# First batch scanned in two token halves, its front on PSUM banks of its own, scores kept in PSUM, one-hots from transposed indices

**Trace summary.** How to read it: one execution, slowest core, us unless ns; L and a number is a source line. 1 busy time by engine, 2 the same in 40 slices (tenths; PEclk the granted TensorE clock), 3 DMA queues, 4 the chain that set the end, 5 groups by cost and what they waited for, 6 DMA issues and landing times. The chain is left out here.

```text
span 431.9 us, 6830 instructions
## 1 busy us (share of the span) xinstructions
PE 344.1 (80%) x1924; PEld 271.4 (63%) x1924; DVE 357.5 (83%) x593; ACT 254.9 (59%) x647; POOL 285.2 (66%) x360
## 2 busy tenths in 40 slices
PE   1857566595785975789989998696979899999987
PEld 0644344373564754568777667475757788787885
DVE  7830299999999999899999999999999997665421
ACT  2461897558795557947865685387574873214231
POOL 1800097477568286629999674489999999626654
PEclk9996588589597795699999999799999999999999
DMA  7920101020200210000000210100100000000000
GB/s 274 367 90 12 64 31 44 24 73 4 74 26 0 68 57 26 24 26 24 27 26 2 74 26 25 49 26 26 50 26 14 13 25 2 0 22 3 3 12 14
DMA packets 12501, 19.14 MB, mean 44 GB/s; under 512 B 1072, under 2 KB 8688, under 8 KB 12208
## 3 DMA queue, kind: packets, MB, share of 16 engines
q1 hardware_dynamic: 12464, 18.71, 13.2%
HBM read 17.59 MB, written 1.11 MB: 43 GB/s over the span
## 5 line engine op out<-in xcount | busy, mean ns | idle before, releaser
L1179 POOL TENSOR_TENSOR bu<-b_rep,dtu 128x512 f32<-128x512 f32 x128 | 164.5, 1294 | 92.6 <-DVE h L1424 44.5
L984 ACT ACTIVATE decay<-dt,small 128x255 f32<-128x255 f32 (+1 forms) x320 | 122.8, 424 | 67.1 <-DVE h L1424 66.7
L1424 DVE TENSOR_TENSOR_SCAN h<-decay,bu 128x512 f32<-128x512 f32 x128 | 154.7, 1211 | 1.8 <-ACT decay L984 0.8
L629 PE MATMUL h_t<-small,h 128*128 128x128 f32 x512 | 85.1, 299 | 35.1 <-DVE acc L1435 34.0
L629 PEld LDWEIGHTS h_t<-small,h 128*128 128x128 f32 x512 | 64.4, 153 | 56.3 <-DVE h L1424 27.8
L1435 DVE SCALAR_TENSOR_TENSOR acc<-h_t,c_t,acc 128x512 f32<-128x512 f32 x120 | 87.5, 729 | 0.2
L738 PE MATMUL work<-xf_t,ffn 128*128 128x256 f32 (+1 forms) x240 | 50.1, 354 | 2.4 <-DVE x L1586 1.5
L738 PEld LDWEIGHTS work<-xf_t,ffn 128*128 128x128 f32 x240 | 39.9, 199 | 8.0 <-issue 4.0
L1213 POOL TENSOR_TENSOR aw<-hg,h 128x256 f32<-128x256 f32 (+1 forms) x60 | 37.3, 625 | 10.0 <-DVE hg L1568 7.7
L560 PE MATMUL work<-xn_t,w_in 128*128 128x256 f32 x128 | 36.0, 435 | 9.8 <-ACT xn_t L880 3.3
L1067 ACT ACTIVATE ht<-work 128x256 f32<-128x256 f32 (+1 forms) x60 | 20.1, 334 | 37.1 <-PE work L752 36.9
(11 more groups left out here) (140 smaller groups left out, 505.6 us busy)
## 6 DMA issues: line engine op xcount, KB each, us to landing
b_rep<-b_rows SPq DMA_DIRECT2D x32, 256.0 KB, 3.4
ffn<-in_ffn SPq DMA_DIRECT2D x1, 3912.0 KB, 15.3
x_t<-in_x SPq DMA_DIRECT2D x4, 256.0 KB, 3.4
w_in<-in_w_in SPq DMA_DIRECT2D x1, 1024.0 KB, 6.6
x_res<-in_x SPq DMA_DIRECT2D x4, 256.0 KB, 3.3
out<-x SPq DMA_DIRECT2D x3, 256.0 KB, 2.1
h<-in_w_x SPq DMA_DIRECT2D x1, 544.0 KB, 7.4
aw<-in_w_out SPq DMA_DIRECT2D x1, 512.0 KB, 8.4
```

The source lines that it names most:

```text
L629: last = turn(h_t[k % 2][:, c * P:c * P + P], h[:, (4 * g + c) % HRING, m * P:m * P + P], ident[:, :])
L984: last = go(bank[:, j, 1:], dt[b % 2][:, c, cols][:, 1:], ACT.Exp, scale=a_log[:, c, n + j:n + j + 1])
L1179: made = tt(into, blocks_of(b_rep[:, g % BRING, :], blocks), dtu[b % 2][:, c:c + 1, cols].to_broadcast([P, blocks, cols.stop - cols.start] ...
L1424: ve.tensor_tensor_scan(h[:, k % HRING, :], decay[k % 2][:, :], bu[:, k % 3, :], 0.0, ALU.mult, ALU.add).then_inc(s["scanned"], 1)
```

**Old kernel.**

| what | value |
|---|---|
| time, median of 3 runs | 435.57 us (433.95 to 436.37) |
| the profiled execution: its time, its span | 433.68 us, 431.9 us |
| busy share: TensorE, VectorE, ScalarE, GpSimd | 80%, 83%, 59%, 66% |
| VectorE busy in 0 to 60 us, 60 to 340 us, 340 to 432 us | 30.5, 274.6, 52.4 us |
| TensorE busy in the same stretches | 33.3, 226.2, 84.7 us |
| ScalarE busy in 60 to 140 us | 58.2 of 80 us |
| granted clock of TensorE: 20 to 80 us, 80 to 140 us, 180 to 260 us, 300 to 400 us | 0.73 to 0.83, 0.74 to 0.86, 0.97 to 1.00, 1.00 |
| decay activations (L984), shortest, median, longest | 346, 457, 497 ns (both shapes together, 128x255 and 128x127; 320 in all) |
| gate of the feed-forward part (L1568): 128x256, 128x128 | 407 ns, 286 ns |

**Reference program.**

```python
x = x + attn(layernorm(x)); x = x + xattn(ctx, ctx, mask, key_mask, layernorm(x)); x = x + ffn(layernorm(x))

# attn: 512 channels, 16 states, 128 ranks
x, z = split(W_in @ h);  x = quant(x)
u = quant(silu(causal_conv4(x) + conv_b))
dt_in, B, C = split(W_x @ u, [128, 16, 16])
dt = softplus(W_dt @ dt_in + dt_bias)
h_t = exp(dt_t * A) * h_(t-1) + (dt_t * u_t) * B_t       # per channel and state, over 256 tokens
y_t = sum over the 16 states of h_t * C_t
out = W_out @ fwht((y + D * u) * silu(z))

# xattn: q and k from ctx, 64 wide, then
scores = (qp @ kp.T) / 8 * layernorm(x);  softmax(where(mask, -inf, scores))

# ffn: top 2 of 8 by gate logits, softmax of the two as weights
h1 = x @ w1.T + 2 * x @ A1.T @ B1.T   (h3 alike);  act = silu(h1) * h3
out += weight * (act @ w2.T + 2 * act @ A2.T @ B2.T)
```

**Modification.** The segment list cuts batch 0 into two token halves, as batch 3 already was, so there are six units instead of five. The front of batch 0 uses several PSUM banks (`head`); the later fronts keep `f_ps` and `r_ps`, with z in `r_ps`. C comes out of the same projection as B, as 32 rows that are transposed (`f_cturn`), instead of a projection of its own (`f_cproj`). The tanh of the convolution's result is written over its PSUM bank, as are, in most cases, the logarithms of the softplus. Scores and probabilities stay in `r_ps`; the tile `sc` is gone. One-hots are made from transposed indices by one comparison on VectorE out of PSUM, where two comparisons for each tile, a transpose and a ScalarE copy stood. `g_one` goes from VectorE to ScalarE. TensorE begins with 13 matmuls on a blank tile. The masks are set later in the order. The tables of beats are all new.

```diff
-SEGMENTS = ((0, 0, TT), (1, 0, TT), (2, 0, TT), (3, 0, 1), (3, 1, 1))
+SEGMENTS = ((0, 0, 1), (0, 1, 1), (1, 0, TT), (2, 0, TT), (3, 0, 1), (3, 1, 1))
...
-DECAY, INPUT, LOAD_B, CARRY, TURN, WEIGH = -8, -12, -56, 12, 44, 52
+DECAY, INPUT, LOAD_B, CARRY, TURN, WEIGH = -8, -12, -56, 16, 44, 52
+WAKE = 13
...
-    "dve.setup_masks": (2,), "pool.hadamard4": (0,), "pe.hadamard_out": (1,), "act.hadamard_out": (2,),
+    "dve.setup_wx_low": (2,), "dve.setup_weights": (0,), "dve.setup_masks": (6, 6, 6, 6), "pool.hadamard4": (0,),
+    "pe.hadamard_out": (2,), "act.hadamard_out": (7,), "dve.setup_conv": (0,), "dve.setup_wx": (1,),
...
 AT_F0 = {
-    "pe.f_proj_x": (480, 481), "pe.f_turn": (480,), "pe.f_conv": (482, 482), "pe.f_proj_z": (480, 483),
-    "pe.f_xproj": (483, 483), "pe.f_cproj": (483,), "pe.f_dtproj": (483, 483), "act.f_norm": (480,),
+    "pe.f_proj_x": (480, 480), "pe.f_turn": (480,), "pe.f_conv": (481, 481), "pe.f_proj_z": (480, 481),
+    "pe.f_xproj": (482, 482), "pe.f_cturn": (484,), "pe.f_dtproj": (483, 484), "act.f_norm": (480,),
...
+        head = {"turn": (f_ps,), "x": (r_ps, ffn_ps[0]), "z": (f_ps, ffn_ps[1]), "conv": (ffn_ps[1], h_t[0]),
+                "xproj": (h_t[1],), "cturn": (h_t[0],), "dt": (r_ps, ffn_ps[0])}
+
+        def front_bank(b, stage, i=0):
+            if b == 0:
+                return head[stage][i]
+            return r_ps if stage == "z" else f_ps
...
+        def log1p(b, i):
+            return pair(front_bank(b, "dt", i)) if b == 0 or i else dt_abs[:, 0:2, :]
...
+            def wake():
+                pe.wait_ge(s["blank_set"], 1)
+                for _ in range(WAKE):
+                    mm(h_t[1][:, :], blank[:, 0:P], blank[:, :], start=True, stop=True)
...
             def f_proj_x(b, i):
-                take(f_ps, ("f_clip", 2 * b + i + 1))
-                project(f_ps, b, i).then_inc(s["f_projx"], 1)
+                bank = front_bank(b, "x", i)
+                take(bank, ("f_clip", 2 * b + i + 1))
+                project(bank, b, i).then_inc(s["f_projx"], 1)
...
-            def f_cproj(b):
-                take(f_ps, ("f_c", b + 1))
-                for a in range(TT):
-                    for k in range(CT):
-                        for part in w_x3:
-                            last = mm(f_ps[:, a * NS:a * NS + NS], u_t[b % 2][:, k, a * P:a * P + P],
-                                      part[:, k, 2 * P:2 * P + NS], start=(n == 0), stop=(n == 3 * CT - 1))
+            def f_cturn(b):
+                pe.wait_ge(s["f_b"], b + 1)
+                bank = front_bank(b, "cturn")
+                take(bank, ("f_c", b + 1))
                 for a in range(TT):
+                    last = turn(bank[:, a * 2 * NS:(a + 1) * 2 * NS], bc_t[:, a * P:a * P + P],
+                                ident[0:2 * NS, 0:2 * NS])
...
             def f_dtproj(b, i):
-                take(f_ps, ("f_pos", 2 * b + i + 1))
+                bank = front_bank(b, "dt", i)
+                take(bank, ("f_dt" if b == 0 or i else "f_pos", 2 * b + i + 1))
...
             def g_turn_hot(u):
                 for i in range(2):
                     for a in tiles:
-                        last = turn(hb[:, i, a * P:a * P + P], hot[:, i, a, :], identb[:, :])
+                        last = turn(pair(f_ps, i)[:, a * P:a * P + P],
+                                    topf[:, a, i:i + 1].to_broadcast([P, P]), ident[:, :])
...
             def f_vtanh(b, i):
                 act.wait_ge(s["f_conv"], 2 * b + i + 1)
-                go(th[:, 2 * i:2 * i + 2, :], v[:, 2 * i:2 * i + 2, :], ACT.Tanh, scale=QS).then_inc(s["f_vtanh"], 1)
+                go(pair(front_bank(b, "conv", i)), v[:, 2 * i:2 * i + 2, :], ACT.Tanh, scale=QS).then_inc(s["f_vtanh"], 1)
...
             def f_silu(b, i):
-                stt(out=o, in0=th[:, 2 * i:2 * i + 2, :], scalar=1.0, in1=o, op0=ALU.add,
+                stt(out=o, in0=pair(front_bank(b, "conv", i)), scalar=1.0, in1=o, op0=ALU.add,
...
             def a_probs(u):
-                    last = go(sc[:, a, :], sc[:, a, :], ACT.Exp, bias=a_nm[:, a:a + 1],
+                    last = go(pair(r_ps, a), pair(r_ps, a), ACT.Exp, bias=a_nm[:, a:a + 1],
...
             def a_gate(u):
-                    last = stt(out=sc[:, a, :], in0=x1[:, a, :], scalar=a_mv[:, a, 0:1], in1=pair(r_ps, a),
+                    last = stt(out=pair(r_ps, a), in0=x1[:, a, :], scalar=a_mv[:, a, 0:1], in1=pair(r_ps, a),
...
             def g_exp(u):
                 go(g_ex[:, part], g_d[:, part], ACT.Exp).then_inc(s["g_exp"], 1)
+                go(g_one[:, part], g_ex[:, part], ACT.Identity, bias=two[:, 0:1], scale=2.0).then_inc(s["g_one"], 1)
...
             def g_hot(u):
-                after(mark(ve.tensor_copy(topf[:, part, :], topi[:, part, :])))
-                for i in range(2):
-                    for a in tiles:
-                        last = ts(hot[:, i, a, :], rank_expert[:, :], topf[:, a, i:i + 1], None, ALU.is_equal)
-                last.then_inc(s["g_hot"], 1)
+                ve.tensor_copy(topf[:, part, :], topi[:, part, :]).then_inc(s["g_topf"], 1)
+
+            def g_hcopy(u):
+                ts(hot_t[:, :, cols], pair(f_ps)[:, :, cols], rank_col[:, 0:1], None,
+                   ALU.is_equal).then_inc(s["g_hcopy"], 1)
...
             def g_weights(u):
-                after(mark(ts(g_one[:, part], g_ex[:, part], 2.0, 2.0, ALU.mult, ALU.add)))
                 ve.reciprocal(g_w[:, b % 2, part], g_one[:, part]).then_inc(s["g_weighted"], 1)
```

More of the change, by code:

```diff
@@ new lines @@
+    "dve.f_conv": (560, 577), "dve.f_gate": (608, 668), "dve.f_dt": (716, 716),
+}
+AT_F1 = {
+    "sp.x_load": (684,), "sp.b_store": (672,), "pe.f_turn": (225,), "pe.f_proj_x": (228, 229),
+    "pe.f_conv": (564, 644), "pe.f_proj_z": (228, 604), "pe.f_xproj": (676, 676), "pe.f_cturn": (708,),
+    "pe.f_dtproj": (692, 724), "act.f_norm": (229,), "act.f_xn_copy": (230,), "act.f_xcopy": (536, 576),
+    "act.f_q": (552, 600), "act.f_tap": (608, 608, 608, 616), "act.f_vtanh": (624, 664), "act.f_u": (656, 672),
+    "act.f_ztanh": (592, 608), "act.f_split": (688,), "act.f_ccopy": (712,), "act.f_abs": (704, 728),
+    "act.f_exp": (704, 728), "act.f_softplus": (736,), "pool.f_rstd": (225,), "dve.f_stats": (226,),
+    "dve.f_clip": (231, 528), "dve.f_conv": (612, 656), "dve.f_silu": (637, 664), "dve.f_uclip": (648, 668),
+    "dve.f_gate": (600, 636), "dve.f_dt": (748, 748), "dve.f_dtu": (748, 748),
@@ L115 @@
[L115 to L119, removed]
@@ new lines @@
+    "pe.ffn_ranks": (548, 556, 566), "dve.g_hot": (416,), "sp.store": (784,), "dve.e_out": (648,), "pe.a_qk": (260,),
+    "sp.res_load": (296,), "dve.o_skip": (312, 320), "pe.g_logits": (389,), "act.n_copy": (369,),
+    "act.g_ecopy": (456,), "dve.g_select": (456,), "pe.g_turn_hot": (452,), "pe.g_turn_e": (460,),
+    "act.g_exp": (400,), "dve.o_x1": (336,), "dve.a_stats": (340,), "dve.a_gate": (344,), "dve.n_stats": (360,),
+    "dve.g_top": (396,), "dve.ffn_gate": (473, 473, 480, 485, 496, 501, 505, 508, 521, 532, 544, 561),
+}
@@ L238, in build @@
         WX = 2 * P + NS
-        w_x3 = [sb(f"w_x3_{i}", [P, CT, WX], BF16) for i in range(3)]
+        w_x3 = [sb(f"w_x3_{i}", [P, CT, P + 2 * NS], BF16) for i in range(3)]
         w_dt = sb("w_dt", [P, DI])
@@ L302, in build @@
         g_w = sb("g_w", [P, 2, TT])
-        hot = sb("hot", [P, 2, TT, P], BF16)
+        rank_col = sb("rank_col", [P, 1])
+        blank = sb("blank", [P, 512], BF16)
+        two = sb("two", [P, 1])
         hot_t = sb("hot_t", [P, 2, T])
@@ L434, in before @@
         def before(u):
-            return max(v for v in range(u) if set(unit(v)[1]) & set(unit(u)[1]))
-        own = {"f0": AT_F0, "f1": AT_F1, "f2": AT_F2, "f3": AT_F3, "r0": AT_R0, "r1": AT_R1, "r2": AT_R2, "r3": AT_R3, "r4": AT_R4}
+            return max((v for v in range(u) if set(unit(v)[1]) & set(unit(u)[1])), default=-1)
+        own = {"f0": AT_F0, "f1": AT_F1, "f2": AT_F2, "f3": AT_F3, "r0": AT_R0, "r1": AT_R1, "r2": AT_R2, "r3": AT_R3, "r4": AT_R4, "r5": AT_R5}
         plans = {}
@@ L546, in f_turn @@
                 pe.wait_ge(s["f_xn"], b + 1)
-                take(f_ps, ("f_xn_t", b + 1))
+                bank = front_bank(b, "turn")
+                take(bank, ("f_xn_t", b + 1))
                 for k in range(DK):
                     for a in range(TT):
-                        last = turn(pair(f_ps, k)[:, a * P:a * P + P], x_t[:, a, k * P:k * P + P], ident[:, :])
+                        last = turn(pair(bank, k)[:, a * P:a * P + P], x_t[:, a, k * P:k * P + P], ident[:, :])
                 last.then_inc(s["f_turned"], 1)
@@ L571, in f_conv @@
                 pe.wait_ge(s["f_quant"], 2 * b + i + 1)
-                take(f_ps, ("f_conv", 2 * b + i + 1))
+                bank = front_bank(b, "conv", i)
+                take(bank, ("f_silu", 2 * b + i + 1))
                 for j in range(2):
@@ L576, in f_conv @@
                         for part in range(3):
```

(79 more changed lines are left out.)

272 lines of the change are left out of this document (135 added, 137 removed).

**Forecast.** Bounds: batch 0's front chain to the first scan, VectorE to the last, then a mostly TensorE tail. 435.5 - 10 - 4 - 1 + 1.5 gave near 422 us, taken as 420 us because front terms seemed undercounted; range 410 to 430.

**After the run.** The kernel now needs 2.7% less time.

The changed kernel takes 423.49 us (median of 4 runs, 420.94 to 424.42) against 434.78 us before: the ratio is 0.973, with a 95% interval of 0.967 to 0.978. The profiled execution took 424.42 us, with a span of 422.6 us.

A forecast was written before the change was run, and what follows sets the result against it.

The forecast's parts named there:

- the other two terms: Stretch of scans: net 4 us gain from VectorE's work, against 1.5 us charged for stalls.
- the front's terms: Front of batch 0: masks 2 us, wait after `u` 3, projection clock 1, C's projection 1, second dt projection 3; sum 10.
- that one item ahead of `u`: Front of batch 0: masks, 3.56 us on VectorE ahead of a clip, move into a later wait; about 2 us.
- The clock term: Front: the 24 projection matmuls took 4.81 us; with more work behind them the clock may hold, 1 us.
- VectorE's work: PSUM operands save about 6 us, one-hots and weights 3 more; halving batch 0 costs about 4.5; net gain 4 us.
- the tail: After the last scan, 72 us, mostly TensorE on the last units: keeps its order of work, 1 us less.
- I charge 1.5 us of stalls: Batch 0's 32 scan steps: stalls from ScalarE's doubled decay activations, in a stretch where it was busy 73%; 1.5 us added.
- ScalarE's extra work: Batch 0's 32 steps: halves double the decay activations, at 346 ns against a median of 457 ns; some 15 us more.
- The strongest way to the other side: Batch 0: ScalarE becomes the limit, its 15 us come through whole, VectorE gains nothing; 440 us; slower had chance 0.06.

**Why the prediction was right, and which of its steps missed.**

**The main cause.** The kernel became 11.3 us faster because the first scan begins earlier, at 41.7 us instead of 54.8 us. With only the new front of batch 0 (PSUM banks of its own, C out of B's projection, later masks, new order) put into the old kernel, that took 418.2 us against 434.2 us, and its two later stretches kept their lengths within 0.3 us. Everything else in the change together costs about 5 us (423.5 against 418.2 us): token halves and new beats cost about 16 us (434.6 us with scores and one-hots as before, against 418.2 us), and scores and one-hots in PSUM bring about 11 of them back (434.6 to 423.5 us). The prediction, 420 us in a range of 410 to 430 us, was right in its direction, its main mechanism and its range. That the number came so close is in part luck. Start and tail together became 19.2 us shorter, where 11 us were forecast; the stretch of scans was to become 2.5 us shorter by the other two terms (4 us less work, 1.5 us of stalls) and became 9.9 us longer.

**The start: 10 us forecast, 13.1 us measured.** The forecast moved its figure from 422 to 420 us because the front's terms were likely too small; they were. Each link can be read by the timelines:

| link | forecast | measured |
|---|---|---|
| up to the last half of `u` (masks later, norm's copy ahead of the weight split, stages overlapped) | -2 | 30.95 to 26.03: -4.9 |
| wait from `u` to its projection | -3 | 3.91 to 0.15: -3.8 |
| that projection's 24 matmuls | -1 | 4.81 to 2.88: -1.9 |
| from its end to the dt projection (C's own projection gone) | -1 | 2.05 to 1.76: -0.3 |
| from the first dt projection's start to the second's end | -3 | 5.24 to 2.32: -2.9 |
| from there to the first scan | 0 | 7.88 to 8.56: +0.7 |

The front had more than the masks to give; the forecast priced only that one item ahead of `u`. The first row would be near -6.1 us without the 1.2 us that the profiled execution lost there: a GpSimd operation of batch 0's norm took 1.41 us instead of 0.19 us beside a product on VectorE. With the new front alone the first scan began at 40.6 us, 14.2 us earlier than before. PSUM banks of its own are the smaller part: with the front back on the two shared banks the first scan came at 45.6 us, 3.9 us later, or 5 us later than in two kernels without that loss (40.6 and 40.7 us). The clock term was right in its direction. In the window of the projection the mean granted clock was 0.58 before, so mostly the lower level of 1.2 GHz, behind idle gaps of TensorE of 1.4, 2.1 and 0.9 us; after, it was 1.00, that is 2.4 GHz, behind gaps of 0.5 and 1.4 us. The two windows, before and then after:

```profile
34.80:39.70 4.90, 4.81 (x24) 2.89 (x24) 0.69 (x1) 0.40 (x1) 0.00 (x0) 0.58 0.00 0
```

```profile
26.10:29.10 3.00, 2.92 (x25) 2.29 (x26) 1.96 (x4) 0.00 (x1) 0.00 (x0) 1.00 0.03 5
```

The 13 matmuls at the start have no part in it: without them the projection took the same 2.88 us and the kernel 422.75 us. Most likely the clock holds because the front's own work comes closer together, which no run varied by itself. The Trainium skill ("TensorE: Matmul & The Clock Gate", Part 1) says that the throttled clock is the default and activity lifts it. The traces agree, with the two granted clocks above.

**VectorE's work: 4 us less forecast, 5.8 us measured, but not where it was counted.** Its busy time fell from 357.5 to 351.8 us. Its two parts were sized well. With batch 0 in one piece and all else as changed VectorE was busy 347.4 us, 10.1 us less than before, where 9 us were forecast for operands out of SBUF, one-hots and weights; the halves add 4.4 us to that (351.8 us), where 4.5 us were forecast. Yet in the stretch of scans the busy time stayed at 300 us. The halves' work falls there, and work moved in from behind the last scan: with scores and one-hots as before, the tail held 28.6 us of VectorE's work instead of 32.3 us. So the gain showed up in the tail, which the forecast had at -1 us and which fell by 6.1 us. In time the operands in PSUM weigh as much as in work: with scores and one-hots made as before, and all else as changed, the kernel took 434.6 us, about 11 us more, and VectorE was busy 9.9 us longer.

**The step that failed: "I charge 1.5 us of stalls".** The forecast held that ScalarE's doubled decays would be the only price of the halves in waiting. VectorE's idle time in the stretch of scans rose by 9.5 us, from 6.4 to 15.9 us, and direct waits for decays rose by 1.6 us only (0.8 to 2.4 us). With half of batch 0's decays left out, ScalarE had 10 us less to do in the first 16 steps, and they took 29.4 instead of 29.7 us; the kernel took 421.6 us. Most of the waits are short ones for TensorE's transposes and projections: 8.7 us in all, against 0.8 us before. They belong to the halves together with their order of issue: VectorE idled 16.3 us in that stretch with the scores back in SBUF, 6.6 us with the new front alone. ScalarE's extra work itself was sized right: 15 us forecast, and 267.1 us busy against 251.6 us with batch 0 in one piece and all else as changed.

**What stays open.** Whether the halves or the new beats cost those 9.5 us of idle time was not separated. With batch 0 in one piece and beats set by hand, the kernel took 442.8 us with 35.5 us idle, which tells of the beats; what halves cost in waits under a fitting order stays open. The shorter tail (64.7 us) was there without halves as well, and 66.9 us with scores in SBUF, against 70.8 us before; so about 2 of the 6.1 us go with the PSUM operands, and the rest most likely with the last units' new beats, which were not tried alone. No kernel with the new front, the PSUM operands and a well-ordered, unsplit batch 0 was built. By the numbers above it is the one to try.

**The strongest way to the other side** was ScalarE as the limit of batch 0, at 440 us. It did not come: ScalarE was busy 26.8 of 29.7 us in the first 16 steps, close to full, but the run with fewer decays shows that it did not set the pace.

**What to carry to other kernels.**

Where a long stretch is bound by one engine, a shorter start moves everything behind it: with the new front alone in the old kernel, the first scan and the end both came 14.2 us earlier. Time it by the first instruction of that stretch, and add up the links of the start before any other term. A change with several parts can hide one that costs: put the part that you believe in into the old kernel alone, because undoing the others in the new one (442.8 us here) also undoes the fit of the order. Where work is drawn forward on engines that issue in order, compare idle time, stretch by stretch, and not just busy time: here 9.5 us of idle time went unseen in a busy time that had not changed. One profiled execution is one sample: 1.2 us of a start hung on whether two operations began together.

**What the runs showed of the hardware.**

One VectorE operation of 128x256 ranged from 471 to 1507 ns with both operands in SBUF, before, and from 475 to 485 ns with one of them in PSUM, after (shortest, median, longest ns):

```profile
L1495 DVE SCALAR_TENSOR_TENSOR x<-sc,a_rec,x x8: 471/484/1507, 162.4 to 395.1; 128x256 f32<-128x256 f32 x8
```

```profile
L1548 DVE SCALAR_TENSOR_TENSOR x<-work,a_rec,x x8: 475/484/485, 104.7 to 386.5; 128x256 f32<-128x256 f32 x8
```

The median is the same; the long cases vanish. The case of 1507 ns began at 249.6 us, beside two products on GpSimd that ended at 250.8 us; the next, with GpSimd idle, took 472 ns:

```profile
248.31 2.50 POOL L1179 TENSOR_TENSOR bu<-b_rep,dtu 128x512 f32<-128x512 f32 x2
```

The Trainium skill ("GPSIMD Engine Reference", section 8, Key points) says that GpSimd shares its SBUF interfaces with VectorE, and that an instruction with two SBUF inputs contends. The traces agree, with 1507 against 485 ns at the longest; no run here varied GpSimd's load alone. It goes the other way too: GpSimd's operation on two columns took 1.41 us where it began at 6.07 us together with VectorE's product of 128x1152, and 0.19 us where it was first.

Halving a ScalarE activation's columns does not halve its time. In steps 0 to 16 the decay of 128x127 took 351 ns (changed kernel), that of 128x255 465 ns (new front alone); ScalarE's list by form, in that order:

```profile
L1037 ACT ACTIVATE decay<-dt,small 128x127 f32<-128x127 f32 x68 | 20.6, 351 | 1.1 <-DVE h L1479 1.0
```

```profile
L1013 ACT ACTIVATE decay<-dt,small 128x255 f32<-128x255 f32 x31 | 13.4, 465 | 6.1 <-DVE h L1456 6.0
```

That is 0.89 ns for each further column (114 ns for 128) and about 240 ns that does not depend on them. So cutting by tokens raised the work of one step from 0.93 to 1.40 us.
